# Routed attention of the third layer: summing scattered outputs straight into the residual rows, with sigmoid, gate and count in one factor

### Which function is being tuned?

```python
def _L2_ffn_ref(x, w_qr, w_kvr, w_q, w_kv, w_out, null_kv, null_token):
    q_top, q_idx = jax.lax.top_k(q_logits, NQ)          # NQ = 256, per batch and gate
    q_scores = jax.nn.sigmoid(q_top)[..., None]
    ...
    attn = jax.nn.softmax(jnp.einsum('bghid,bghjd->bghij', q, k) * DH ** (-0.5), axis=-1)
    o = jnp.einsum('bghij,bghjd->bghid', attn, v)
    ...
    o = jnp.einsum('bgne,gde->bgnd', o, w_out)
    o = o * q_scores
    summed = jnp.zeros_like(x).at[b2, flat_idx].add(flat_o)
    counts = jnp.zeros((b, n), x.dtype).at[b2, flat_idx].add(1.0)[..., None]
    meaned = summed / jnp.clip(counts, 1e-05)
    return jnp.where(counts > 0, meaned, null_token)

x = x + jnp.tanh(g_ffn[2]) * _L2_ffn_ref(_layernorm(x, axis=-1), ...)
x = x + jnp.tanh(g_xattn[3]) * _L3_xattn_ref(_layernorm(x, axis=-1), ctx_1024, ctx_1024)
```

### What does the change do?

`send_back` adds to `c.x` instead of to a separate sum, with one factor per row: sigmoid x layer gate / count. The factors are made by `shares` in the first pair. The null token times gate, for rows that no gate picked, is added to `c.x` in the first two pairs (`add_null`), one batch in each. The first batch's rows are complete after pair 3, so their statistics, their inverse root (GpSimd) and their normalised copy are made in pairs 4 and 5. The second batch's statistics are taken within the last `send_back`. The block after the pairs keeps the aggregation and normalising of the second batch, and the transposes of all 16 tiles; the inverse root is a power on GpSimd in place of a square root on ScalarE and a reciprocal.

```diff
@@ inside the block of the pairs, VectorE
+                def shares():
+                    for b in range(B):
+                        dve.tensor_scalar(msk[:, b, :, :], posT[:, :, b * 2 * GATES:b * 2 * GATES + GATES], 0.0, None,
+                                          ALU.is_ge).then_inc(s["step"], 1)
...
+                    dve.tensor_reduce(n_, msk[:, :, :, :].rearrange("p b t g -> p (b t) g"), AX.X, ALU.add).then_inc(s["step"], 1)
...
+                    dve.tensor_scalar(fill, zero, c.tg[:, 5:6], None, ALU.mult).then_inc(s["step"], 1)
...
+                    dve.tensor_scalar(part, inv, c.tg[:, 5:6], None, ALU.mult).then_inc(s["step"], 1)
...
+                        dve.tensor_tensor(share[:, :, q], sigT[:, :, q], part[:, b * ST_:(b + 1) * ST_].unsqueeze(2).broadcast_to(
+                            [P, ST_, GATES]), ALU.mult).then_inc(s["shared"], 1)
+
+                def add_null(b):
+                    for t in range(b * ST_, (b + 1) * ST_):
+                        dve.scalar_tensor_tensor(out=tok(c.x, t), in0=nul[:, :], scalar=fill[:, t:t + 1], in1=tok(c.x, t),
+                                                 op0=ALU.mult, op1=ALU.add).then_inc(s["nulled"], 1)
+
+                def statistics(t):
+                    dve.bn_stats(c.stats[:, t, 0:6], tok(c.x, t)).then_inc(s["stat"], 1)
+
                 def send_back(i):
                     for f in range(ST_ // 2):
                         dve.wait_ge(s["scattered"], 4 * i + f + 1)
...
                         for u in range(2):
                             t = 2 * f + u
-                            to = tok(acc, i // GATES * ST_ + t)
-                            src = c.banks[OB[1 - f % 2]][:, u * D:(u + 1) * D]
-                            sig_ = sigT[:, t, row(i):row(i) + 1]
-                            if i % GATES == 0:
-                                ins = dve.tensor_scalar(to, src, sig_, None, ALU.mult)
-                            else:
-                                ins = dve.scalar_tensor_tensor(out=to, in0=src, scalar=sig_, in1=to, op0=ALU.mult, op1=ALU.add)
+                            to = tok(c.x, i // GATES * ST_ + t)
+                            ins = dve.scalar_tensor_tensor(out=to, in0=c.banks[OB[1 - f % 2]][:, u * D:(u + 1) * D],
+                                                           scalar=share[:, t, row(i):row(i) + 1], in1=to, op0=ALU.mult, op1=ALU.add)
                         ins.then_inc(s["summed"], 1)
+                        if i == PAIRS - 1 and f:
+                            dve.wait_ge(s["summed"], 4 * i + f)
+                            for u in range(2):
+                                statistics(ST_ + 2 * f - 2 + u)
+
+                def norm_first():      # 8 bn_stats, 8 bn_aggr on the first batch
...
+                def centre_first():    # 8 tensor_scalar: xn of the first batch
...
                     att_max(c, dve, s, a, m, i, 2 * i + 1, 1, None)
+                    if i == 0:
+                        shares()
                     att_normalise(c, dve, s, a, m, 2 * i, 0)
                     finish(2 * i)
+                    if i < B:
+                        dve.wait_ge(s["step"], 7)
+                        add_null(i)
+                    if i == GATES:
+                        norm_first()
+                    if i == GATES + 1:
+                        centre_first()
                     att_normalise(c, dve, s, a, m, 2 * i + 1, 1)
                 finish(T - 1)
                 send_back(PAIRS - 1)
+                dve.wait_ge(s["summed"], 4 * PAIRS)
+                for t in range(T - 2, T):
+                    statistics(t)
@@ after the block of the pairs
-        def mean(dve, s, t):           # per tile: times 1/count, plus null token, times gate into x
...
-        norm_and_turn(c, c.x, c.xn, mean, names="step mean_done null_added")
+            @block.vector
+            def _(dve):
+                for t in range(ST_, T):
+                    dve.bn_aggr(c.stats[:, t, 6:8], c.stats[:, t, 0:6]).then_inc(s["aggr"], 1)
+                for h in range(2):
+                    dve.wait_ge(s["rstd"], h + 1)
+                    for t in range(ST_ + 4 * h, ST_ + 4 * h + 4):
+                        dve.tensor_scalar(tok(c.xn, t), tok(c.x, t), c.stats[:, t, 6:7], c.stats[:, t, 7:8],
+                                          ALU.subtract, ALU.mult).then_inc(s["xn_ready"], 1)
+
+            @block.gpsimd
+            def _(pool):
+                for h in range(2):
+                    var = c.stats[:, ST_ + 4 * h:ST_ + 4 * h + 4, 7]
+                    pool.wait_ge(s["aggr"], 4 * h + 4)
+                    pool.tensor_tensor(var, var, c.eps.broadcast_to([P, 4]), ALU.add).then_inc(s["eps_added"], 1)
+                    pool.wait_ge(s["eps_added"], h + 1)
+                    pool.tensor_tensor(var, var, c.neg_half.broadcast_to([P, 4]), ALU.pow).then_inc(s["rstd"], 1)
...
+            @block.tensor
+            def _(pe):
+                for j in range(T // 2):
+                    if j >= H:                 # H = 4: the first 8 tiles are ready already
+                        pe.wait_ge(s["xn_ready"], 2 * (j - H + 1))
+                    for q in range(4):
+                        t, k = 2 * j + q // KD, q % KD
+                        mm = pe.transpose(c.banks[j][:, q * P:(q + 1) * P], c.xn[:, t * D + k * P:t * D + (k + 1) * P], c.ident[:, :])
+                    mm.then_inc(s["turned"], 1)
```

More of the change, by code:

```diff
@@ L2661, in layer2_routed @@
         osh = c.sb(ctx, "gate_out_halves", [P, 2, 2, D], F32R)
-        cnt = c.sb(ctx, "counts", [P, 4 * T])
+        cnt = c.sb(ctx, "counts", [P, 5 * T])
+        share = c.sb(ctx, "sigmoid_shares", [P, ST_, NR])
         msk = c.sb(ctx, "picked_tok", [P, B, ST_, GATES])
@@ L2669, in layer2_routed @@
             "osb": c.wa[:, 6144:6656], "ot": c.wa[:, 6656:7168].rearrange("p (k n) -> p k n", k=4)})
-        acc = c.xnT[:, :, :].rearrange("p k n -> p (k n)")
-        s = Sems(c, "nulls_loaded places_stored places_loaded0 places_loaded1 sel_ready gathered0 gathered x0_evac x_evac qkv_done "
+        n_, inv, zero, part, fill = (cnt[:, n * T:(n + 1) * T] for n in range(5))
+        s = Sems(c, "step shared nulled nulls_loaded places_stored places_loaded0 places_loaded1 sel_ready gathered0 gathered x0_evac x_evac qkv_done "
                     "kv_evac keys_ready back_ready scattered summed high_ready finished halved" + ATT + TAIL)
@@ L2875, in keys @@
                     ins.then_inc(s["keys_ready"], 1)
+                def shares():
+                    for b in range(B):
+                        dve.tensor_scalar(msk[:, b, :, :], posT[:, :, b * 2 * GATES:b * 2 * GATES + GATES], 0.0, None,
+                                          ALU.is_ge).then_inc(s["step"], 1)
+                    dve.wait_ge(s["step"], 2)
+                    dve.tensor_reduce(n_, msk[:, :, :, :].rearrange("p b t g -> p (b t) g"), AX.X, ALU.add).then_inc(s["step"], 1)
+                    dve.wait_ge(s["step"], 3)
+                    dve.tensor_scalar(inv, n_, 1e-5, None, ALU.max).then_inc(s["step"], 1)
+                    dve.tensor_scalar(zero, n_, 0.0, None, ALU.is_equal).then_inc(s["step"], 1)
+                    dve.wait_ge(s["step"], 4)
+                    dve.reciprocal(inv, inv).then_inc(s["step"], 1)
+                    dve.wait_ge(s["step"], 5)
+                    dve.tensor_scalar(fill, zero, c.tg[:, 5:6], None, ALU.mult).then_inc(s["step"], 1)
+                    dve.wait_ge(s["step"], 6)
+                    dve.tensor_scalar(part, inv, c.tg[:, 5:6], None, ALU.mult).then_inc(s["step"], 1)
+                    dve.wait_ge(s["step"], 8)
+                    for b in range(B):
+                        q = slice(b * 2 * GATES, b * 2 * GATES + GATES)
+                        dve.tensor_tensor(share[:, :, q], sigT[:, :, q], part[:, b * ST_:(b + 1) * ST_].unsqueeze(2).broadcast_to(
[6 more added lines that the diff above has]
+                    dve.bn_stats(c.stats[:, t, 0:6], tok(c.x, t)).then_inc(s["stat"], 1)
                 def send_back(i):
@@ L2879, in send_back @@
                         dve.wait_ge(s["scattered"], 4 * i + f + 1)
-                        if i % GATES and f == 0:
-                            dve.wait_ge(s["summed"], 4 * i)
+                        if f == 0:
+                            if i:
+                                dve.wait_ge(s["summed"], 4 * i)
+                            dve.wait_ge(s["shared"], B)
+                            dve.wait_ge(s["nulled"], ST_ * (i // GATES + 1))
                         for u in range(2):
                             t = 2 * f + u
-                            to = tok(acc, i // GATES * ST_ + t)
-                            src = c.banks[OB[1 - f % 2]][:, u * D:(u + 1) * D]
-                            sig_ = sigT[:, t, row(i):row(i) + 1]
-                            if i % GATES == 0:
-                                ins = dve.tensor_scalar(to, src, sig_, None, ALU.mult)
-                            else:
```

(49 more changed lines are left out.)

### What did one profiled run look like?

The page is one execution under the profiler, slowest core; times in us unless marked ns, Lnnn a source line. Parts: engine busy times, 40 slices in busy tenths (PEclk is TensorE's granted clock), DMA queues, the critical chain, the costliest instruction groups (busy, mean ns, idle before and its releaser), DMA issues. The chain is left out here.

```text
span 2512.5 us, 34441 instructions
## 1 busy us (share of the span) xinstructions
PE 1939.9 (77%) x12060; PEld 1428.2 (57%) x12064; DVE 1266.4 (50%) x2381; ACT 784.9 (31%) x1864; POOL 321.8 (13%) x520
## 2 busy tenths in 40 slices
PE   5698699967999963399989996899840499994635
PEld 3476455543333443399989984788630388883512
DVE  5887322234777753022222226877738544436467
ACT  2366011112332332123223322666510133331343
POOL 0222011110111021511111114121200000000000
PEclk9799699988999976699999998999965699997766
DMA  2100100000000021678788742000000112200100
GB/s 83 64 2 2 38 0 0 0 0 5 0 1 0 1 82 41 236 293 308 299 316 313 294 161 92 1 2 1 2 1 0 57 49 84 82 36 7 35 0 34
DMA packets 48100, 189.81 MB, mean 76 GB/s; under 512 B 5747, under 2 KB 31707, under 8 KB 36844
## 3 DMA queue, kind: packets, MB, share of 16 engines
q0 software_dynamic: 14304, 131.08, 13.7%
q1 hardware_dynamic: 33684, 57.23, 6.5%
HBM read 171.72 MB, written 16.58 MB: 75 GB/s over the span
## 5 line engine op out<-in xcount | busy, mean ns | idle before, releaser
L2126 PEld LDWEIGHTS bank<-weights_b,expert_weights 128*128 128x128 f32 x2496 | 326.7, 193 | 16.5 <-issue 1.7
L2126 PE MATMUL bank<-weights_b,expert_weights 128*128 128x128 f32 x2496 | 331.8, 276 | 1.1 <-ACT weights_b L2157 1.1
L2186 DVE TENSOR_TENSOR weights_b<-weights_b,bank 128x128 f32<-128x128 f32 x312 | 89.4, 287 | 347.3 <-ACT weights_b L2168 346.0
L2168 ACT ACTIVATE weights_b<-bank 128x128 f32<-128x128 f32 x312 | 86.6, 278 | 293.1 <-PE bank L2126 289.8
L1149 PE MATMUL bank<-xn_feat,weights_b 128*128 x320 | 147.4, 604 | 4.1 <-DVEq L1283 4.1
L2136 PE MATMUL bank<-xn_feat,weights_b 128*128 128x256 f32 x416 | 126.0, 385 | 6.7 <-DVE weights_b L2186 6.4
L1173 DVE TENSOR_TENSOR hidden<-silu,bank 128x512 f32<-128x512 f32 x40 | 27.5, 687 | 158.0 <-ACT silu L1167 157.0
L1149 PEld LDWEIGHTS bank<-xn_feat,weights_b 128*128 128x128 f32 x320 | 61.8, 195 | 66.9 <-issue 64.8
L2468 ACT ACTIVATE p_l<-p_l,least_l 128x154 f32<-128x154 f32 x256 | 82.1, 410 | 56.6 <-DVE least_l L2507 56.6
L1416 PE MATMUL bank<-xn_feat,weights_a 128*128 128x512 f32 x192 | 92.5, 605 | 5.7 <-DVE slot_attn L1538 5.7
L1167 ACT ACTIVATE silu<-bank 128x512 f32<-128x512 f32 x40 | 23.9, 598 | 210.3 <-PE bank L1151 173.0
(11 more groups left out here) (490 smaller groups left out, 4222.1 us busy)
## 6 DMA issues: line engine op xcount, KB each, us to landing
weights_b<-in_L_gates SPq DMA_DIRECT2D x8, 2048.0 KB, 7.8
sorted_x<-weights_b SPq DMA_DIRECT2D x1, 4992.0 KB, 16.5
weights_b<-sorted_x SPq DMA_DIRECT2D x39, 128.0 KB, 8.5
sorted_y<-weights_b SPq DMA_DIRECT2D x39, 128.0 KB, 8.1
weights_a<-place_rows_wide SPq DMA_DIRECT2D x8, 512.0 KB, 3.6
x_tok<-in_x SPq DMA_DIRECT2D x1, 2048.0 KB
out_x<-x_tok SPq DMA_DIRECT2D x4, 512.0 KB, 2.9
consts<-in_consts SPq DMA_DIRECT2D x1, 1344.0 KB
```

The costliest lines, as they stand in the source:

```text
L2126: mm = pe.matmul(c.banks[m % 4][:, j * SG:(j + 1) * SG], w[:, o:o + P], xsT[:, p, k, :], start=(k == 0), stop=(k == KD - 1), skip_group_ch ...
L2168: act.activation(sg[:, m % 4, :], c.banks[m % 4][:, 0:SG], ACT.Silu).then_inc(s["silu_done"], 1)
L2186: dve.tensor_tensor(hT[:, m % 4, :], sg[:, m % 4, :], c.banks[m % 4][:, SG:2 * SG], ALU.mult).then_inc(s["h_ready"], 1)
```

### What were the times without the change?

| what | value |
| --- | --- |
| device time, median of 3 | 2511.07 us |
| time of the profiled execution | 2514.31 us |
| its span | 2512.5 us |
| TensorE busy | 1939.9 us (77%) |
| VectorE busy | 1266.4 us (50%) |
| ScalarE busy | 784.9 us (31%) |
| GpSimd busy | 321.8 us (13%) |
| mean granted TensorE clock | 0.882 of full speed |
| the stretch 2218.80 to 2255.30 us (one pair): TensorE, VectorE busy | 35.27, 16.68 us |
| the stretch 2295.50 to 2342.00 us (closing block and start of the next layer): TensorE, VectorE busy | 12.97, 35.33 us |

### Faster or slower?

The edit saved 0.89% of the run time.

The changed kernel takes 2488.65 us (median of 5 runs, 2485.77 to 2494.46) against 2513.44 us of the kernel before (median of 5, 2505.41 to 2515.88; the first three of them gave 2511.07). The ratio is 0.9911, with a 95% interval of 0.9889 to 0.9932, so it is faster by 24.8 us or 0.9%. The forecast was 2484 us with a range of 2476 to 2492 us.

A forecast was written before the change was run, and what follows sets the result against it. TensorE was taken to pace each pair (busy 35.3 of 36.5 us), VectorE the 37.85 us serial stretch between layers. Sum: 2511.1 - 30.2 (stretch) + 2.5 (statistics) + 0.5 (moved work) = 2483.9 us; predicted 2484, range 2476 to 2492 us.

The forecast's parts named there:

- Serial stretch: Between the last send-back and the next layer's first work: 7.6 us in place of 37.85 us, 30.2 us less.
- Statistics in the last send-back: In the last send-back, 8 statistics of 0.35 us each, 2.8 us in all, of which 2.5 us shows.
- Moved work is free: Work moved into the pairs fits VectorE's idle time and should be free; 0.5 us allowed in all.
- spare time of 0.8 us: After `finish(0)`, null additions, reciprocal and normalise fit by some 0.8 us before TensorE needs the second tile's normalised output.
- The way to the other side: Inserted blocks delay every pair, 16 us exposed; layer four at half clock 20 us longer: about 2515 us, slower, chance 0.01.
- the allowance: For work moved into the pairs, 0.5 us added to the forecast sum.

### Why was the prediction right, and where its sizes were off?

**The main cause.** The time fell because a serial stretch between two layers shrank: from the start of the last send-back (VectorE adding the last pair's scattered outputs) to the next layer's first work it was 41.85 us before, and 14.63 and 13.90 us in two traces of the changed kernel, 27.2 to 27.95 us less. The timed gain is 24.8 us (2513.44 to 2488.65 us, ratio 0.9911, interval 0.9889 to 0.9932), and 0.9898 (0.9882 to 0.9915) in a second set of runs. Behind that send-back VectorE was busy 32.6 of 37.85 us before, and TensorE 5.4 us, with the transposes at the end, so the time that VectorE no longer spends there comes off the program. The traces add up to that: the whole span is 25.8 and 23.9 us shorter in the two traces of the changed kernel, and all other code took 1.4 and about 4 us longer.

**The three parts of it**, each by a kernel that puts one more back into the stretch:

| what no longer stands in the stretch | kernel that shows it | stretch, us | part, us |
| --- | --- | --- | --- |
| a pass for the division and one for the sum (factor folded into the send-back), the waits between three dependent passes per tile, and the counts (1.1 us, now in pair 0) | only factors and direct sums changed, 2501.51 us | 26.71, from 41.85 | 15.1 |
| 16 null additions (the null token for rows that no gate picked), moved into pairs 0 and 1 | null additions in the pairs, all normalising behind them, 2496.28 us | 20.47 | 6.2 |
| first batch's normalising, moved into pairs 4 and 5; second batch's statistics within the last send-back; root on GpSimd | the full change, 2488.65 us | 14.63 and 13.90 | 5.8 and 6.6 |

The ratios of the timed runs follow the same ladder: 0.9939, 0.9922, and 0.9911 and 0.9898 for the full change. By the traced stretches alone one would expect 0.9940, 0.9915 and 0.989, and each lies within the interval measured. Neighbouring intervals overlap, so the sizes of the parts rest on the traces, one for each kernel and two for the full change.

The largest part can be read tile by tile. VectorE's last pass over `x` comes every 1.63 us before, and every 0.72 us with only factors and direct sums changed:

```profile
2298.91 0.48 DVE L2961 SCALAR_TENSOR_TENSOR x_tok<-xn_feat,tanh_gates,x_tok 128x256 f32<-128x256 f32 x1
...
2300.54 0.48 DVE L2961 SCALAR_TENSOR_TENSOR x_tok<-xn_feat,tanh_gates,x_tok 128x256 f32<-128x256 f32 x1
```

```profile
2303.80 0.47 DVE L2985 SCALAR_TENSOR_TENSOR x_tok<-null_wide,counts,x_tok 128x256 f32<-128x256 f32 x1
...
2304.52 0.47 DVE L2985 SCALAR_TENSOR_TENSOR x_tok<-null_wide,counts,x_tok 128x256 f32<-128x256 f32 x1
```

Over 16 tiles that is 14.6 us, and with the 1.1 us of the counts 15.7 us. VectorE's busy time fell by 12.8 us between the two kernels (1266.4 to 1253.6), so most of this part is passes that are no longer made, and the rest is waits between them.

**Serial stretch: right.** The prediction said that the 37.85 us behind the last send-back shrink to what the second batch still needs. It priced what stays behind the last statistics at 7.6 us, from the next layer's own normalising of four tiles. It was 8.64 us in the first trace of the changed kernel and 7.90 in the second (2299.98 to 2307.88 us). The timeline of the changed kernel in its second trace:

```profile
2298.58 1.40 DVE L2906 BATCH_NORM_STATS2 stats<-x_tok 128x6 f32<-128x256 f32 x4
...
2301.02 5.35 PE L3041 MATMUL bank<-ident,xn_tok 128*128 128x128 f32 x32 [3.96 <-PEq L103]
...
2302.81 2.84 DVE L3015 TENSOR_SCALAR xn_tok<-x_tok,stats 128x256 f32<-128x256 f32 x8 [1.15 <-POOL stats L3025]
...
2307.88 0.48 DVE L3218 TENSOR_SCALAR ctx_sixteenth<-ctx_feat 128x616 f32<-128x616 f32 x1 [2.22 <-PEq L103]
```

The 32 transposes took 5.35 us here and 6.13 us in the first trace, and that is the whole difference of the two closings. In the first trace the granted clock was 0.65 of full between 2297.0 and 2305.6 us, so mostly the lower level (1.2 GHz), against 0.78 from 2300.0 to 2307.9 us in the second, and the transposes ended 1.49 us behind VectorE's last row in place of 0.72. The sum took VectorE's rows as the pace-setter and left the clock out.

**Statistics in the last send-back: right in kind, a little too dear.** The prediction said that 2.8 us of statistics would show as 2.5 us, since VectorE's slack against TensorE was only 0.37 us ahead of two banks. Measured: the send-back with its statistics took 6.0 us in place of 4.0, so 2.0 us show. The 0.37 us wait is gone from the row. Behind the loop the eight would take 2.7 us at the same 0.34 us each, an estimate; that was not tried.

**Moved work is free: right, by a small margin.** The prediction allowed 0.5 us for it; it cost nothing that the traces show. With the null additions and the first batch's normalising left out, pairs 1 to 6 kept their lengths to 0.1 us (36.35, 36.37, 42.13, 36.37, 36.37, 36.45 against 36.39, 36.38, 42.15, 36.37, 36.43, 36.44) and the program took 2487.41 us, ratio 0.9887 (0.9869 to 0.9906). With all of it done twice, TensorE waited 1.92 us for VectorE in the first pair, where it had not waited at all, and the pairs lengthened by 6.8 us in the trace. It is free because of where it stands: behind `finish` (the end of a query tile's output), where VectorE had idled before an output that TensorE turns only after the next pair's keys and values. The prediction's spare time of 0.8 us there was 1.2 us by the trace.

**The 4.7 us between 2484 and 2488.65 us** are not in the sum. Half of them is the starting point: the kernel before was 2.4 us slower with two more runs (median 2513.44 for 2511.07). The other half is the gain, 24.8 us timed for 27.2 predicted, and 27.2 lies within the interval of the ratio. In the traces it is not the stretch that fell short: the prediction's terms for it make 27.7 us (30.2 less 2.5), and the traces have 27.2 and 27.95. What took longer is code ahead of the routed part, the same in both kernels, by 1.5 and 3.4 us in the two traces of the changed kernel. One step of 3.0 us stands in it: between two instructions of ScalarE at 973.9 and 1571.8 us, 597.9 us passed in the kernel before and in one of the six traces of edited kernels, and 600.9 or 601.0 us in the other five. As one edited kernel lacks the step it need not belong to the change, but there is a single trace of the kernel before, and the cause stays open. The five runs of the changed kernel alone lie between 2485.8 and 2494.5 us, so that the point came within 5 us is in part luck.

**The way to the other side** (inserted blocks hold up every pair, and the last layer runs at the lower clock) did not happen. The last layer (attention and quantised part) took 180.1 us before, and 181.1 and 180.7 us after. The prediction's sum for it was off as well: 2483.4 us without the allowance, with 16 us of exposed work and 20 us of slow clock, makes 2519 us and not 2515, and the moved work at the prices of its rows (0.45, 0.35 and 0.35 us a tile) is 12.8 us and not 16.

**Two regimes, and the table loads.** "Perfetto Trace Analysis" of the Trainium skill, section Optimization Strategy, says that a kernel whose most-contended engine changes over time may gain by interleaving those regimes. The traces agree: in a pair TensorE was busy 35.3 of 36.5 us, behind the last send-back VectorE 32.6 of 37.85 us, and laying the second's work into the first's gaps gave most of the 6.2 and 5.8 to 6.6 us above. "ScalarE: Activation LUTs" of the Trainium skill, section What ACT_TABLE_LOAD costs, gives about 1283 ns for one load. The kernel before had two around the square root, 1.28 us each in its timeline, and the changed kernel has neither; but both lay beside longer waits (the second ended at 2333.65 us, the first exponential began at 2334.81 us), so losing them took nothing off the path. The root itself did not get cheaper by the change of engine: VectorE stood 1.16 us before its first normalised row for GpSimd, where with ScalarE it stood 0.39 us and spent 0.3 us on the reciprocal (in the kernel with the normalising behind the pairs).

### What carries over to other kernels?

Look for the stretch between two layers in which one engine works alone, and price it by its timeline from the last line of the one to the first line of the other: there every pass counts in full (16 null additions were 6.2 us), while the same pass cost nothing in the idle slot of the loop before it. First fold factors into a pass that exists already (here 15.1 us for the sigmoid, gate and count in one scalar), then move what is complete early, such as a first batch's normalising (here 12.0 to 12.8 us for the null additions, that normalising and the second batch's statistics together). Before moving work into a slot, compare its length with the time from the engine's last work to the moment at which the consumer really takes the result, and not with the engine's busy share: VectorE was idle for half of each pair, and 3.25 us of null additions cost nothing there, yet with another 3.25 us in the same place TensorE waited 1.9 us.

### What did the runs show of the hardware that was not expected?

TensorE's granted clock fell in stretches in which TensorE was busy throughout, and not always in the same place. Stretches of 6 us in pair 3 (the last pair of the first batch), of the kernel before and then of the changed kernel in the first of its two traces (start and end, length, then busy time and instructions of PE, PEld, DVE, ACT and POOL, then granted clock, DMA share, GB/s):

```profile
2128.13:2134.13 6.00, 6.00 (x47) 6.00 (x46) 0.69 (x1) 0.92 (x6) 0.19 (x1) 1.00 0.00 0
...
2140.13:2146.13 6.00, 6.00 (x30) 4.93 (x29) 0.69 (x1) 0.00 (x0) 0.00 (x0) 0.72 0.01 3
```

```profile
2129.89:2135.89 6.00, 6.00 (x30) 5.51 (x29) 0.91 (x3) 2.05 (x12) 0.19 (x1) 0.72 0.00 0
...
2141.89:2147.89 6.00, 6.00 (x39) 4.54 (x39) 1.65 (x4) 0.00 (x0) 0.00 (x0) 1.00 0.01 3
```

Counted from the pair's copy of the values (2104.13 and 2105.89 us), the same fall to 0.72 stands 12 us apart in the two. In six of the seven traces pair 3 is 42.1 to 43.2 us long from its copy to the next; in the seventh, where a fall to 0.72 came in pair 2, it is 40.7 us. One such fall in pair 6 of one kernel goes with 37.95 us instead of 36.4. So a fall is worth about 1.5 us, as much as several of the effects studied here. "TensorE: Matmul & The Clock Gate" of the Trainium skill, section What's actually happening, says that activity releases the throttle. One fall agrees with it: earlier in the same pair the clock was 0.81 and 0.79 in stretches in which TensorE was busy only 3.13 of 6 us. The two falls shown do not bear it out as far as busy time goes, for TensorE had been busy 5.5 to 6.0 of each 6 us in the two stretches before them; busy time does not tell how fully the array works. What brings them about is not settled by these runs.
